# One float32 probability tensor per head, a plain float32 value product on 64-column array tiles, and the next block's norm inside the units

**Trace summary.** The page is one execution under the profiler, slowest core; times in us unless marked ns, Lnnn a source line. Parts: engine busy times, 40 slices in busy tenths (PEclk is TensorE's granted clock), DMA queues, the critical chain, the costliest instruction groups (busy, mean ns, idle before and its releaser), DMA issues.

```text
span 453.9 us, 7222 instructions
## 1 busy us (share of the span) xinstructions
PE 412.9 (91%) x2546; PEld 356.2 (78%) x2546; DVE 364.0 (80%) x612; ACT 253.5 (56%) x433; POOL 216.4 (48%) x185
## 2 busy tenths in 40 slices
PE   7975979989998999989999899979999899999997
PEld 6863768769886888769887688868897698878977
DVE  4899598886998699985998879985899869875551
ACT  2793618852388335862388523873358633884270
POOL 3689326852098223952168520981239520781020
PEclk9998899989999999999999999998999999999999
DMA  5800010000100020000100010000200000000101
GB/s 125 254 1 1 1 46 2 0 1 30 65 0 2 1 69 23 0 0 23 46 23 0 0 63 29 0 0 0 69 23 0 0 23 5 19 1 1 46 1 46
DMA packets 13303, 11.85 MB, mean 26 GB/s; under 512 B 2739, under 2 KB 13031, under 8 KB 13287
## 3 DMA queue, kind: packets, MB, share of 16 engines
q1 hardware_dynamic: 12743, 11.60, 8.2%
q10 hardware_dynamic: 544, 0.03, 0.1%
HBM read 7.44 MB, written 4.19 MB: 26 GB/s over the span
## 4 chain that ended last, share of the span: by engine, by line
PE 44%; DVE 36%; issue 12%; ACT 5%; DMA 1%; POOL 1%; DVEq 0%; SPq 0%; ACTq 0%; POOLq 0%
PE g_ps L284 20%; PE s_ps L284 10%; DVE s_sub L671 6%; DVE smax L667 6%; PE t_ps L292 5%; DVE vy L614 4%; DVE st L600 3%; DVE qT L635 3%; PE s_ps L306 3%; PE t_ps L349 3%; DVE count L726 3%; PE t_ps L284 3%; DVE xn L622 2%; DVE x L719 2%; DVE y L612 2%
## 5 line engine op out<-in xcount | busy, mean ns | idle before, releaser
L824 POOL TENSOR_TENSOR hT<-h_f,hT 128x512 fp32r<-128x512 f32 x56 | 88.6, 1582 | 100.1 <-ACT h_f L509 98.1
L284 PE MATMUL g_ps<-x2nT,w 128*128 128x512 f32 x384 | 99.2, 395 | 0.8 <-DVE x2nT L628 0.8
L284 PEld LDWEIGHTS g_ps<-w,hT 128*128 128x128 f32 x672 | 81.4, 189 | 1.4
L284 PE MATMUL g_ps<-w,hT 128*128 128x256 f32 x672 | 82.0, 279 | 0.0
L284 PEld LDWEIGHTS g_ps<-x2nT,w 128*128 128x128 f32 x384 | 68.9, 188 | 13.9 <-ACT h_f L509 1.4
L284 PE MATMUL s_ps<-pT,v_cur 128*128 128x512 f32 x288 | 75.8, 421 | 0.0
L518 ACT ACTIVATE pT<-t_ps 128x640 fp32r<-128x640 f32 x60 | 42.3, 705 | 47.3 <-PE t_ps L349 46.2
L284 PEld LDWEIGHTS s_ps<-pT,v_cur 128*128 128x128 f32 x288 | 57.3, 203 | 11.9
L644 DVE TENSOR_TENSOR pT<-e_f,pT 128x640 fp32r<-128x640 f32 x43 | 58.2, 1355 | 7.4 <-ACT e_f L522 7.4
L667 DVE TENSOR_REDUCE smax<-s_ps 128x8 f32<-128x616 f32 x64 | 50.4, 788 | 4.5 <-PE s_ps L306 4.1
L671 DVE TENSOR_TENSOR s_sub<-s_ps,smax 128x616 f32<-128x616 f32 x64 | 50.8, 794 | 2.6
(11 more groups left out here) (89 smaller groups left out, 570.3 us busy)
## 6 DMA issues: line engine op xcount, KB each, us to landing
x_sb<-in_x_dram SPq DMA_DIRECT2D x7, 512.0 KB, 3.6
out_dram<-x2b SPq DMA_DIRECT2D x14, 256.0 KB, 2.1
w_raw<-in_L_ffn_W_dram SPq DMA_DIRECT2D x2, 1024.0 KB, 8.3
x_sb<-in_x_dram SPq DMA_DIRECT2D x2, 256.0 KB, 3.2
out_dram<-x2b SPq DMA_DIRECT2D x4, 128.0 KB, 1.7
ctx_sb<-in_ctx_dram SPq DMA_DIRECT2D x1, 308.0 KB
wq_raw<-in_L_xattn_Wq_dram SPq DMA_DIRECT2D x1, 256.0 KB, 5.7
wo_raw<-in_L_xattn_Wo_dram SPq DMA_DIRECT2D x1, 256.0 KB, 5.0
```

Of the source, the lines that this page charges most:

```text
L284: last = nc.tensor.matmul(o, lhs(a, s), rhs(b, s), start=(j == 0), stop=(j == n - 1))
L824: nc.gpsimd.tensor_tensor(hT[:, LO, k, :], h_f[:, k % 2, :], f(hT[:, HI, k, :]), ALU.subtract).then_inc(h_lo, 1)
```

**Starting point.**

| what | before |
|---|---|
| median of 3 runs | 454.12 us (452.37 to 455.78) |
| span of the profiled execution | 453.9 us |
| TensorE (PE) busy | 412.9 us, 91% |
| VectorE (DVE) busy | 364.0 us, 80% |
| ScalarE (ACT) busy | 253.5 us, 56% |
| GpSimd (POOL) busy | 216.4 us, 48% |
| mean granted TensorE clock | 0.981 of full speed |

**Reference program.**

```python
qh = (layernorm(x) @ Wq + bq)  # 16 heads of 16
kh, vh = ctx @ Wk + bk, ctx @ Wv + bv
p = softmax(qh kh^T / sqrt(16))          # 77 keys
x = x + (p @ vh, heads side by side) @ Wo + bo
x = x + relu(layernorm(x) @ W1 + b1) @ W2 + b2   # 256 -> 1024 -> 256
```

**Patch.** The probabilities of a head are one plain float32 tensor of 77 keys x 512 rows, written by one exponential per unit; the split into two parts is gone. For that, s_sub is transposed head by head, eight transposes of 77 columns in place of five of 128. The value product of a head is a plain float32 matmul with 64 output rows: a group of four heads fills the two 64-column halves of the array (pair), and the two heads of a half add up into the same bank (odd). The layout of the sums changes, so the division runs on pieces of 32 partitions: eight logarithms, two exponentials over all partitions and eight products a block, in place of four, four and four. The statistics of the next block's norm move to units 1 to 3, its moments to unit 4 and the norm itself to unit 6. Some small operations of the norm are merged. The masks and row layout of the value matrix are gone from the set-up.

```diff
--- before.py
+++ after.py
@@ -43,19 +43,18 @@
 GROUPS = HEADS // GH
 GD = GH * DH
 GROW = GH * KEYS
-PC = -(-SROW // P)
-PW = PC * P
-PAIRS = 3
+HPB = 4
+VB = HEADS // HPB
+VM = 4 * DH
 UNITS = HALVES * NT
 SCALE = float(DH) ** -0.5
 EPS = 1e-5
 HI, LO = 0, 1
 
-POOL_UNITS = (0, 3)
-POOL_UNITS_0 = tuple(range(UNITS - 1))
 POOL_HIDDEN = (2, 5)
 
-STAT_UNITS_0, STAT_UNITS = (7, 7, 7, 7), (1, 2, 4, 5)
+STAT_UNITS_0, STAT_UNITS = (2, 2, 3, 3), (1, 1, 2, 2)
+MOMENTS_UNIT, NORM_UNIT = 4, 6
 
 
 WARM_CTX, WARM_NORM, WARM_SCORES, WARM_ROWS, WARM_ROWS2 = 9, 6, 5, 2, 16
...
@@ -94,23 +93,23 @@
         zero_sb = sb("zero_sb", [P, 1])
 
         k_rep = sb("k_rep", [P, 2, NB * KEYS])
-        v_rows = sb("v_rows", [P, PC, 2, NB, DH])
         p_mask = sb("p_mask", [P, HH])
         k_mask = sb("k_mask", [P, GH])
-        v_mask = sb("v_mask", [P, 2, PAIRS, GH])
         k_cur = sb("k_cur", [P, 2, GH, KEYS], F32R)
-        v_cur = sb("v_cur", [P, 2, PAIRS, 2, P], F32R)
+        v_all = sb("v_all", [KEYS, NB, 2, VM])
+        v_cur = sb("v_cur", [KEYS, 2, VM])
 
         x_sb = sb("x_sb", [P, NT, D])
         xb = sb("xb", [P, NT, D])
         xn = sb("xn", [P, NT, D])
         xnT = sb("xnT", [P, 2, KC, BLK], F32R)
         qT = sb("qT", [P, GROUPS, BLK], F32R)
-        s_sub = sb("s_sub", [P, 2, PW])
-        e_f = sb("e_f", [P, 2, PW])
-        pT = sb("pT", [P, 2, HALVES, PC, BLK], F32R)
+        s_sub = sb("s_sub", [P, 2, SROW])
+        pT = sb("pT", [KEYS, HEADS, BLK])
+        rden = sb("rden", [P, HALVES, BLK])
         att = sb("att", [P, HALVES, BLK])
         attT = sb("attT", [P, 2, HALVES, BLK], F32R)
+        held = sb("held", [P, 1])
         smax = sb("smax", [P, 2, HH])
 
         x2 = sb("x2", [P, NT, D])
...
@@ -156,7 +148,7 @@
         def subT(ffn, k):
 
             ps = t_ps if ffn or k % 2 == 0 else g_ps
-            return ps[:, :, :].rearrange("p a b -> p (a b)")[:, 0:PW]
+            return ps[0:KEYS, :, :].rearrange("p a b -> p (a b)")
 
 
         kv_loaded, wk_loaded = sem("kv_loaded"), sem("wk_loaded")
...
@@ -200,27 +190,12 @@
         pieces = w1_pieces + w2_pieces
         EARLY_PIECES = len(pieces) - UNITS // 2
 
-        def group_part(g):
-
-            a = (g % 2) * 64
-            return slice(a, a + 64), slice(64 - a, 128 - a)
-
-        def pool_units(i):
-            return POOL_UNITS_0 if isinstance(i, int) and i == 0 else POOL_UNITS
-
-        def prob_low_done(i, k):
-
-            units = pool_units(i)
-            before = sum(u < k for u in units)
-
-            more = 0 if isinstance(i, int) and i == 0 else len(POOL_UNITS_0) - len(POOL_UNITS)
-            if k in units:
-                return p_lo_pool, len(units) * i + before + 1 + more
-            return p_lo, (UNITS - len(units)) * i + k - before + 1 - more
-
-        def rows_after(ffn):
-
-            return 2 if ffn else 1
+        ROWS_AFTER = 1
+
+        def pair_rows(g, pair):
+
+            row, den = (g % 2) * VM + pair * 2 * DH, pair * VM + 2 * DH
+            return slice(row, row + 2 * DH), slice(den, den + 2 * DH)
 
         def values_bank(g):
 
...
@@ -343,11 +318,9 @@
                     eng.wait_ge(e_done, 8 * i + k)
                 if not ffn and k >= 2:
                     eng.wait_ge(e_done, 8 * i + k - 1)
-                if not ffn and k == 1:
-                    eng.wait_ge(v_rows_made, 1)
-                for c in range(PC):
-                    last = nc.tensor.transpose(subT(ffn, k)[:, c * P:(c + 1) * P],
-                                               s_sub[:, k % 2, c * P:(c + 1) * P], ident[:, :])
+                for h in range(HH):
+                    last = nc.tensor.transpose(subT(ffn, k)[:, h * P:(h + 1) * P],
+                                               s_sub[:, k % 2, h * KEYS:(h + 1) * KEYS], ident[:, :])
                 last.then_inc(subT_ps, 1)
                 if k + 2 < UNITS:
                     scores(k + 2)
...
@@ -362,21 +335,22 @@
                     transpose_unit(i, k, ffn)
 
                 eng.wait_ge(v_ready, i + 1)
-                for g in range(4):
-                    hf, gg = divmod(g, 2)
-                    if gg == 0:
-                        for pool in (False, True):
-                            units = [u for u in range(NT * (hf + 1)) if (u in pool_units(i)) == pool]
-                            if units:
-                                eng.wait_ge(*prob_low_done(i, units[-1]))
-                    mm3(s_ps[:, values_bank(g), :], lambda a, j: v_cur[:, gg, j, a, :],
-                        lambda b, j: pT[:, b, hf, 2 * gg + j, :], range(PAIRS)).then_inc(pv_ps, 1)
-                    if more and g == rows_after(ffn):
+                for g in range(VB):
+                    if g % 2 == 0:
+                        eng.wait_ge(e_done, 8 * i + NT * (g // 2 + 1))
+                    for odd in range(2):
+                        for pair in range(2):
+                            last = nc.tensor.matmul(s_ps[pair * VM:(pair + 1) * VM, values_bank(g), :],
+                                                    v_cur[:, odd, :], pT[:, HPB * g + 2 * pair + odd, :],
+                                                    start=(odd == 0), stop=(odd == 1))
+                    last.then_inc(pv_ps, 1)
+                    if more and g == ROWS_AFTER:
+                        eng.wait_ge(e_done, 8 * (i + 1))
                         transpose_rows(xn, xn_done, xnT_ps, i + 1)
                 if not ffn:
                     keep_warm(WARM_ROWS)
                     eng.wait_ge(xnT_lo, 2 * (i + 2))
-                    eng.wait_ge(att_done, 4 * i + 2)
+                    eng.wait_ge(att_done, 8 * i + 4)
                     queries()
                     eng.wait_ge(w_lo_pool, 1)
                 else:
...
@@ -483,7 +449,7 @@
 
             def inv_std(n, i):
 
-                eng.wait_ge(nmean_done[n], i + 1)
+                eng.wait_ge(aggr_done[n], 4 * (i + 1))
                 nc.scalar.activation(lnv[n][:, :], mv[n][:, :, 1], ACT.Ln, bias=eps_sb[:, :]).then_inc(lnv_done[n], 1)
                 eng.wait_ge(lnv_done[n], i + 1)
                 nc.scalar.activation(rstd[n][:, :], lnv[n][:, :], ACT.Exp, scale=-0.5).then_inc(rstd_done[n], 1)
...
@@ -514,30 +480,28 @@
                 for k in range(UNITS):
                     hf, t = divmod(k, NT)
                     eng.wait_ge(subT_ps, 8 * i + k + 1)
-                    src = subT(ffn, k).rearrange("p (c t) -> p c t", t=P)
-                    nc.scalar.activation(pT[:, HI, hf, :, t * P:(t + 1) * P], src, ACT.Exp,
-                                         scale=SCALE).then_inc(p_hi, 1)
-                    if k >= 2:
-                        eng.wait_ge(*prob_low_done(i, k - 2))
-                    nc.scalar.activation(e_f[:, k % 2, :], subT(ffn, k), ACT.Exp,
+                    src = subT(ffn, k).rearrange("p (h t) -> p h t", t=P)
+                    nc.scalar.activation(pT[:, hf * HH:(hf + 1) * HH, t * P:(t + 1) * P], src, ACT.Exp,
                                          scale=SCALE).then_inc(e_done, 1)
                     if ffn:
                         hidden(i - 1, k)
                     elif k % 2 == 1:
                         weight_high(EARLY_PIECES + k // 2)
-
-                if more:
-                    inv_std(0, i + 1)
-                for g in range(4):
-                    num, den = group_part(g)
+                    if more and k == MOMENTS_UNIT:
+                        inv_std(0, i + 1)
+
+                for g in range(VB):
+                    eng.wait_ge(pv_ps, 4 * i + g + 1)
                     hf = g // 2
-                    eng.wait_ge(pv_ps, 4 * i + g + 1)
-                    nc.scalar.activation(att[num, hf, :], s_ps[den, values_bank(g), :], ACT.Ln).then_inc(log_done, 1)
-                    eng.wait_ge(log_done, 4 * i + g + 1)
-                    nc.scalar.activation(att[num, hf, :], att[num, hf, :], ACT.Exp, scale=-1.0).then_inc(inv_done, 1)
+                    for pair in range(2):
+                        num, den = pair_rows(g, pair)
+                        nc.scalar.activation(rden[num, hf, :], s_ps[den, values_bank(g), :], ACT.Ln).then_inc(log_done, 1)
+                    if g % 2 == 1:
+                        eng.wait_ge(log_done, 8 * i + 2 * (g + 1))
+                        nc.scalar.activation(rden[:, hf, :], rden[:, hf, :], ACT.Exp, scale=-1.0).then_inc(inv_done, 1)
                     if g == 2:
                         att_high(i, 0)
-                    if more and g == rows_after(ffn):
+                    if more and g == ROWS_AFTER:
                         rows_high(xnT, xnT_ps, xnT_hi, i + 1)
                 att_high(i, 1)
                 if more:
...
@@ -555,7 +519,7 @@
                 nc.scalar.activation(high, raw, ACT.Copy).then_inc(w_hi, 1)
 
             def att_high(i, hf):
-                eng.wait_ge(att_done, 4 * i + 2 * hf + 2)
+                eng.wait_ge(att_done, 8 * i + 4 * hf + 4)
```

(153 more changed lines are left out.)

**Effect.** The edit cost 4.9% of the run time.

| | before | after |
|---|---|---|
| median of 4 runs | 453.49 us (452.37 to 455.78) | 477.02 us (475.88 to 479.36) |
| span of the profiled execution | 453.9 us | 474.9 us |
| mean granted TensorE clock | 0.981 | 0.950 |

The ratio is 1.0493, with a 95% interval of 1.0436 to 1.0550: the change made the kernel 4.9% slower. The ratios in this document leave out executions that lie in a slow state, more than 1.5% above the fastest of the same kernel. These are lines of the page of the kernel after: busy times, the granted clock in 40 slices, the chain that ended last by engine, and the unit transposes and the output projection (idle time before them at the end of the row).

A forecast was written before the change was run, and what follows sets the result against it. TensorE was taken as nearly always busy in the stretch ending each block's attention units. Terms of -1.9 - 0.9 + 1.4 + 1.1 - 0.6 gave -0.9 us a block, about -7 us over eight blocks: 447 us, between 432 and 480.

The forecast's parts named there:

- The step that failed: Between the value matmuls: TensorE's idle time for the next block's norm goes as the norm moves into the units, -1.9 us a block.
- The division: After the last value group: four VectorE products replace one, about 6.9 us against 5.76 us of feed-forward cover, +1.1 us a block.
- The transposes: In the attention units: eight transposes instead of five add 2.6 us a block, charged +1.4 as part fills TensorE's waits.
- The value product: At the block's end: 16 plain float32 matmuls with overlapping array halves take 7.6 to 8 us against 8.7, -0.9 us a block.
- The way to the other side: In the value product: array halves do not overlap, 16 us instead of 8, about 510 us; slower by over 1% had chance 0.30.
- The short operations: In the norm and set-up: both get shorter and give back about 0.6 us a block.

**Why the prediction was wrong.**

I forecast 447 us, 1.5% faster; the kernel took 477.0, 4.9% slower than 453.5.

**Main cause: the next block's norm stands ahead of the last unit's work on VectorE.** In unit 6 it takes VectorE 4.5 us, and the last unit's transposes wait for it, 1.8 us in six blocks and 3.5 in the first. In the first block TensorE's clock fell right behind that wait; in the other six it fell only at the output projection, behind a second wait. With the norm moved to unit 7 and nothing else changed the kernel took 449.6 us: 27.4 us less, and 1.25% faster than the kernel before. That this is near my 447 us does not bear out my sum: a wait of 2.1 us for the division, the slow clock in three projections of its trace and dearer transposes are still in it.

**The step that failed** was "the norm moves into the units, where VectorE loses its split of the probabilities, so I drop that idle time: -1.9 us a block". The idle time between the value matmuls did go. But I subtracted it as if VectorE's free time in the units were free at every point. It had time on average; at unit 6 it had the last maximum and subtraction to make, and TensorE had only one unit's work left to do meanwhile. The norm was also slower there: the four steps that write the normalized rows (xn) took 3.2 us with two GpSimd operations (on the hidden values, hT) beside them, against 1.4 us in the kernel before, with GpSimd idle. With the norm moved to unit 7 they took 2.4 us with one such operation beside them, and 1.4 in the first block, with none. The Trainium skill, GPSIMD Engine Reference, Specifications, says that GpSimd shares its SBUF interfaces with VectorE; these durations agree with it, but no run here takes GpSimd's work away and leaves the norm in unit 6. An estimate, from 0.6 us for the norm's small steps in the first block, with GpSimd idle, and these 1.4 us: undisturbed the norm would take 2.0 us instead of 4.5, and the wait of 1.8 us would be gone.

**The division: right in kind, too small.** I charged 1.1 us a block for its longer way behind the value matmuls, as 6.9 us against 5.76 us of cover. The way was 7.8 us from the end of the value matmuls to the projection and the wait 2.1 us, because the rounding of the first half stands between the steps of the second on both ScalarE and VectorE. In the last block, with half the cover, TensorE waited 6.0 us. With those roundings moved behind the last product and nothing else changed, the way was 6.2 us, the wait 0.6 us, and the kernel took 455.8 us.

**The clock was in no term of the sum.** The projection took 4.63 us at a granted clock of 0.63 instead of 3.0 at full clock, and the first block's value matmuls 13.4 us at half clock instead of 7.2. The two waits work together here: with either made short, the projection came back to 3.1 us (in all traced blocks but three of the execution with the norm moved). So that share is in both gains: 27.4 us for the norm, 21.2 for the division, and 43.2 for the two together (433.8 us).

**The transposes: too small.** I charged 1.4 us a block of the 2.6 that three more in each unit cost on TensorE, for they would fill waits. Added to the kernel before alone they cost 16.2 us, 2.0 a block.

**The value product: right.** I put it at 7.6 to 8 us if the two halves of the array overlap; it takes 7.3, 0.46 us for a matmul of 512 columns, where a plain one alone was estimated at 1.0. The Trainium skill, TensorEngine Tiling (Array Packing), Key Properties, says that tiles run in parallel, and the trace agrees with that number, though no run has the same matmuls without the two halves. The way to the other side that I named, 510 us without overlap, did not happen; the slowdown came from where I had booked a gain.

**The short operations.** I gave 0.6 us a block back for a shorter norm and set-up; the stretch from the projection to the next block's first transposes got 1.7 us shorter; no run separates which operation did it.

**What to carry to other kernels.**

An operation that is moved into an engine's free time is best placed after the last operation there that another engine waits for: ask at each point who waits next, not what the engine's mean load is, and read what the operation costs beside the other engines' work at that point. Where two waits of TensorE stand close together, count the clock as well as the wait, and read the granted clock of the stretch behind each. When a faster product ends earlier, the chain behind it needs as much cover as before, so lay its operations in the order in which the last consumer needs them.

**What the runs showed of the hardware.**

In the changed kernel TensorE's clock fell at the start of the first block's value matmuls, after 3.47 us of waiting, and stayed at half through the rest of their 13.4 us (granted 0.55 and 0.50, TensorE busy for 6.40 of 6.40 and 7.00 of 7.00 us). Being busy with these matmuls did not bring it back there, while the clock of the projection in the later blocks rose again within its 4.63 us (0.63 on average). The Trainium skill, TensorE: Matmul & The Clock Gate, Part 1: The HAM clock gate, says that the gate has two levels and that activity releases it; the levels agree with these rows, but here busy matmuls alone did not release it.

The same wait can cost or not cost the clock. In the execution with the norm moved, one projection behind a 2.1 us wait was granted 1.00 and another, behind the same work, 0.63. With the division reordered and the norm left in unit 6, one block's value matmuls behind a 1.8 us wait ran at 0.55 and 0.50, 13.4 us, and those of the five other blocks behind such a wait took 7.3 us. The times of such a kernel spread with the clock: the eleven executions with the division reordered lay between 454.7 and 465.3 us, and from the fastest to the slowest their mean granted clock fell from 0.974 to 0.948. With both waits made short, five executions lay between 431.3 and 434.4 us, with clocks from 1.000 to 0.988.

In the changed kernel's norm, VectorE's step on 128 x 256 float32 values took 0.41 us ahead of GpSimd's operations of 128 x 512, and 1.13 and 1.46 us beside them.
